# Starting the layer stage inside the last group of a graph attention kernel

## What was changed

The layer stage is no longer a stage of its own. Chunk `ch` may be finished once item `final_items(ch)` is added (790, 797, 804, ... of 832), since no later item can reach its blocks; chunks 0 and 1 are complete before the last group's own sums. VectorE, ScalarE and TensorE each get one fixed sequence in which the pieces of the last group (scans, weights, sums, adds) and the chunks alternate. With it come: scaled copies in other memory (`q_all` and `onehot`), other PSUM banks, chunk loads before the last store of the base rows, the last group's weights as one exponential and copies on ScalarE, whole batches weighed at once instead of items, and the normalisation of chunks 0 to 5 on ScalarE (`Identity` with scale and shift) instead of VectorE. The arithmetic is otherwise the same.

```diff
-        h3 = Space(onehot, 2 * G * P)
-        anb = [h3.take(NB * CN).rearrange("p (b n) -> p b n", b=NB) for _ in range(2)]
+        assert s3.at <= G * 2 * D and NB * CN <= min(BLOCKS * D, G * P)
+        anb = [Space(t, NB * CN).take(NB * CN).rearrange("p (b n) -> p b n", b=NB) for t in (q_all, onehot)]
+        last_weights = fwd
...
+        TURN_BANKS = (0, 2)
+        OUT_BANKS = ((3, 1), (6, 7))
+        def parts_of(ch):
+            return ((0, 3), (3, CB)) if ch < 3 else ((0, CB),)
+        def parts_before(ch):
+            return sum(len(parts_of(c)) for c in range(ch))
+        def final_items(ch):
+            return min(TILES + ch * CB + CB - 1, GROUPS * G)
...
+            def weigh_last(b):
+                g = GROUPS - 1
+                if b == 0:
+                    dve.wait_ge(s_last_weights, 1)
+                dve.wait_ge(s_item_sums, g * 2 * NBATCH + 2 * (b - WR) + 2)
+                rows = rows_of(1, b)[:, :, D:2 * D]
+                o, l0 = b // (IL // 4) * H * IL, b % (IL // 4) * 4
+                each = last_weights[:, o:o + H * IL].rearrange("p (h l) -> p l h", h=H)[:, l0:l0 + 4, :]
+                v.tensor_tensor(wv[:, b % WR, :, 0:D].rearrange("p u (h k) -> p u h k", h=H),
+                                rows.rearrange("p u (h k) -> p u h k", h=H),
+                                each.unsqueeze(3).broadcast_to([P, 4, H, DK]), ALU.mult).then_inc(s_weighted, 1)
...
-            def products3(ch, par):
-                ag = agg[:, bass.ds(ch * (CB * W), CB * W)].rearrange("p (c w) -> p c w", c=CB)
+            def factors(ch):
+                dve.wait_ge(s_added, final_items(ch))
+                ag = agg[:, ch * CB * W:(ch + 1) * CB * W].rearrange("p (c w) -> p c w", c=CB)
                 chained(v.tensor_scalar(rden, ag[:, :, D:W], 1e-30, None, ALU.max), s_factors, ch * V3, 1)
                 chained(v.reciprocal(rden, rden), s_factors, ch * V3, 2)
-                cab = ca[:, bass.ds(ch * (CB * NB), CB * NB)].rearrange("p (c b) -> p b c", b=NB)
-                chained(v.tensor_tensor(factor[par], rden.unsqueeze(1).broadcast_to([P, NB, CB, H]),
+                cab = ca[:, ch * CB * NB:(ch + 1) * CB * NB].rearrange("p (c b) -> p b c", b=NB)
+                chained(v.tensor_tensor(factor[ch % 2], rden.unsqueeze(1).broadcast_to([P, NB, CB, H]),
                                         cab.unsqueeze(3).broadcast_to([P, NB, CB, H]), ALU.mult),
                         s_factors, ch * V3, V3)
+            def part(ch, k):
+                ag = agg[:, ch * CB * W:(ch + 1) * CB * W].rearrange("p (c w) -> p c w", c=CB)
+                if k == 0 and ch == 0:
+                    dve.wait_ge(s_edge_queries, GROUPS * NBATCH)
+                if k == 0 and ch == 1:
+                    dve.wait_ge(s_item_sums, (GROUPS - 2) * 2 * NBATCH + -(-NB * CN // (2 * P)))
+                if k == 0 and ch >= 2:
+                    dve.wait_ge(s_products_turned, (ch - 1) * CB)
+                c0, c1 = parts_of(ch)[k]
+                for b in range(NB):
+                    pr = v.tensor_tensor(anb[ch % 2][:, b, c0 * D:c1 * D].rearrange("p (c h k) -> p c h k", c=c1 - c0, h=H),
+                                         ag[:, c0:c1, 0:D].rearrange("p c (h k) -> p c h k", h=H),
+                                         factor[ch % 2][:, b, c0:c1].unsqueeze(3).broadcast_to([P, c1 - c0, H, DK]),
+                                         ALU.mult)
+                pr.then_inc(s_products_made, 1)
...
-            def normalise(ch, par):
+            def inverse(ch):
                 dve.wait_ge(s_deviation, ch + 1)
                 v.reciprocal(rstd, rstd).then_inc(s_inverse_deviation, 1)
                 dve.wait_ge(s_inverse_deviation, ch + 1)
-                after(dve, s_stored, ch, 16, 0)
-                for c in range(CB):
-                    v.tensor_scalar(yo[:, c * D:(c + 1) * D], y[par][:, c * D:(c + 1) * D],
-                                    mv[:, c, 0:1], rstd[:, c:c + 1], ALU.subtract, ALU.mult)\
-                        .then_inc(s_normalised, 1)
+                v.scalar_tensor_tensor(shift, mv[:, :, 0], -1.0, rstd, ALU.mult, ALU.mult).then_inc(s_shift, 1)
...
+            g = GROUPS - 1
+            late = adding(g - 1, ADDS[0] + ADDS[1])
+            scans, carried, tops, differences = maxima(g, 1, GROUPS // 2 - 1)
+            batches = [adding(g, (2 * b, 2 * b + 1)) for b in range(NBATCH)]
+            def batch(b):
+                for add in batches[b]:
+                    add()
+            v.memset(eps, EPS)
+            late[0]()
+            late[1]()
+            factors(0)
+            part(0, 0)
+            scans()
+            late[2]()
+            late[3]()
+            part(0, 1)
+            carried()
+            late[4]()
+            late[5]()
+            tops()
+            late[6]()
+            late[7]()
+            differences()
+            factors(1)
+            part(1, 0)
+            part(1, 1)
+            late[8]()
+            late[9]()
+            residual(0, 0)
+            weigh_last(0)
+            rescale(g)
+            weigh_last(1)
+            batch(0)
+            factors(2)
+            part(2, 0)
+            inverse(0)
+            part(2, 1)
+            weigh_last(2)
+            batch(1)
+            weigh_last(3)
+            batch(2)
+            residual(1, 1)
+            factors(3)
+            inverse(1)
+            part(3, 0)
+            weigh_last(4)
+            batch(3)
+            weigh_last(5)
+            batch(4)
+            residual(2, 0)
+            factors(4)
+            inverse(2)
+            part(4, 0)
+            weigh_last(6)
+            batch(5)
+            weigh_last(7)
+            batch(6)
+            residual(3, 1)
+            factors(5)
+            inverse(3)
+            part(5, 0)
+            batch(7)
+            residual(4, 0)
+            factors(6)
+            inverse(4)
+            part(6, 0)
+            residual(5, 1)
+            inverse(5)
+            dve.wait_ge(s_shift, CHUNKS - 1)
+            dve.wait_ge(s_normalised, (CHUNKS - 2) * CB)
             finish(CHUNKS - 1, 0)
...
-            store_pair(PAIRS - 1)
...
+            sp.wait_ge(s_weighted, (GROUPS - 2) * NBATCH + 4)
+            sp.wait_ge(s_base_stored, 16 * (GROUPS - 4))
             load(0, 0)
             load(1, 1)
+            store_pair(PAIRS - 1)
+            sp.wait_ge(s_base_stored, 16 * PAIRS)
...
+            def last_exponentials():
+                act.wait_ge(s_maxima, (GROUPS - 1) * MX + MX_DIFF)
+                a_.activation(last_weights, diff, ACT.Exp).then_inc(s_last_weights, 1)
+            def copy_weights(b):
+                g = GROUPS - 1
+                act.wait_ge(s_last_weights, 1)
+                act.wait_ge(s_item_sums, g * 2 * NBATCH + 2 * (b - WR) + 2)
+                o, l0 = b // (IL // 4) * H * IL, b % (IL // 4) * 4
+                each = last_weights[:, o:o + H * IL].rearrange("p (h l) -> p l h", h=H)[:, l0:l0 + 4, :]
+                a_.activation(wv[:, b % WR, :, D:W], each, ACT.Copy).then_inc(s_weights, 1)
...
+            def normalise(ch, par, cs):
+                act.wait_ge(s_shift, ch + 1)
+                after(act, s_stored, ch, 16, 0)
+                hold(act)
+                for c in cs:
+                    a_.activation(yo[:, c * D:(c + 1) * D], y[par][:, c * D:(c + 1) * D], ACT.Identity,
+                                  bias=shift[:, c:c + 1], scale=rstd[:, c:c + 1]).then_inc(s_normalised, 1)
+            NORMS = {5: (0, 2), 6: (2, 4), CB: (4, CB)}
+            SECOND_NORMS = {6: (0, 3), CB: (3, CB)}
+            LAST_NORMS = {3: (0, 2), 4: (2, 4), 5: (4, CB)}
+            def stage3(ch, norms, weights, root=3):
+                par = ch % 2
+                for c in range(1, CB if ch == CHUNKS - 1 else CB + 1):
+                    if c < CB:
+                        copy_products(ch, par, c)
+                    else:
+                        copy_products(ch + 1, 1 - par, 0)
+                    if c == root:
                         deviation(ch - 1)
+                    if c in norms:
+                        normalise(ch - 1, 1 - par, range(*norms[c]))
+                    if c in weights:
+                        copy_weights(weights[c])
+            carry_terms(GROUPS - 1)
+            for c in range(CB - 1):
+                copy_products(0, 0, c)
+            last_exponentials()
+            copy_weights(0)
+            copy_weights(1)
+            copy_products(0, 0, CB - 1)
+            rise_exp(GROUPS - 1)
+            copy_weights(2)
+            copy_weights(3)
+            copy_products(1, 1, 0)
+            stage3(1, SECOND_NORMS, {4: 4, CB: 5}, root=4)
+            stage3(2, NORMS, {4: 6, CB: 7})
+            for ch in range(3, CHUNKS - 1):
+                stage3(ch, NORMS, {})
+            stage3(CHUNKS - 1, LAST_NORMS, {}, root=2)
...
+            def multiply(ch, c):
+                par = ch % 2
+                if c == 0:
```

(138 more changed lines are left out.)

6 lines of the change are left out of this document (1 added, 5 removed).

## What the kernel has to compute

```python
k, q, v = (_decomp(x, node_type, w_comp, w_basis) for each of k, q, v)   # [n, H, DK]
kt = einsum('nhi,thij->tnhj', k, relation_att)[edge_type, src]
e = (q[dst] * kt).sum(-1) * relation_pri[edge_type] * scale
ex = exp(e - segment_max(e, dst)[dst])
a = ex / segment_sum(ex, dst)[dst]
vt = einsum('nhi,thij->tnhj', v, relation_msg)[edge_type, src]
agg = segment_sum(a[..., None] * vt, dst).reshape(n, DH)
out = relu(_decomp(agg, node_type, w_comp_a, w_basis_a) + x @ loop_weight + bias)
return layernorm(x + out)
```

## Where the time went without the edit

| | |
|---|---|
| median of 3 runs | 1372.42 us (1368.87 to 1373.59) |
| the profiled execution, time | 1369.63 us |
| its span in the profile | 1367.9 us |
| busy: TensorE, VectorE | 1070.5 us (78%), 1003.1 us (73%) |
| busy: ScalarE, GpSimd | 786.9 us (58%), 891.3 us (65%) |

### One profiled run, no edit

The page is one execution under the profiler, slowest core; times in us unless marked ns, Lnnn a source line. Parts: engine busy times, 40 slices in busy tenths (PEclk is TensorE's granted clock), DMA queues, the critical chain, the costliest instruction groups (busy, mean ns, idle before and its releaser), DMA issues.

```text
span 1367.9 us, 30242 instructions
## 1 busy us (share of the span) xinstructions
PE 1070.5 (78%) x6847; PEld 879.3 (64%) x6848; DVE 1003.1 (73%) x2909; ACT 786.9 (58%) x2221; POOL 891.3 (65%) x930
## 2 busy tenths in 40 slices
PE   6999999677777677777777677777777687776798
PEld 3545554567666566666776666666766676665798
DVE  6797748687778676767767676776767677676797
ACT  3777767666666564656555565654555665451244
POOL 3566727767777777777777777777777777772000
PEclk9999989988888887888778888987778888786799
DMA  6989785334434444444434444433443443433043
GB/s 189 371 322 366 302 320 149 107 110 117 120 114 117 114 118 119 116 114 118 117 109 116 120 116 115 117 113 115 116 117 113 120 116 111 116 112 95 2 124 104
DMA packets 109636, 194.50 MB, mean 142 GB/s; under 512 B 23353, under 2 KB 75412, under 8 KB 103196
## 3 DMA queue, kind: packets, MB, share of 16 engines
q0 software_dynamic: 41680, 113.71, 29.1%
q1 hardware_dynamic: 65868, 78.84, 16.5%
q10 hardware_dynamic: 1920, 0.36, 0.2%
HBM read 134.15 MB, written 59.48 MB: 142 GB/s over the span
## 4 chain that ended last, share of the span: by engine, by line
POOL 32%; PE 27%; issue 20%; DVE 12%; DVEq 5%; ACT 2%; DMA 2%; POOLq 1%; ACTq 0%; SPq 0%
POOL kv L1292 32%; PE pb L1622 6%; DVE agg L766 3%; PE pb L1643 3%; PE pb L1693 3%; PE pb L1900 3%; DVEq L737 3%; PE pb L1787 3%; PE pb L1735 2%; PE pb L1878 2%; DMA kv<-table,idx_now 1%; DVE work L721 1%; PE pb L1724 1%; PE pb L1897 1%; DVE kv L471 1%
## 5 line engine op out<-in xcount | busy, mean ns | idle before, releaser
L1292 POOL DMA_INDIRECT kv<-table,idx_now x832 | 790.4, 950 | 288.2 <-issue 248.3
L766 DVE TENSOR_TENSOR agg<-agg,pb 128x136 f32 x832 | 242.1, 291 | 202.0 <-issue 74.0
L1787 PE MATMUL pb<-work,onehot 128*128 128x136 f32 x1664 | 327.2, 329 | 76.1 <-DVE agg L766 41.5
L1787 PEld LDWEIGHTS pb<-work,onehot 128*128 128x128 f32 x1664 | 272.5, 229 | 96.9 <-issue 72.6
L1735 PE MATMUL pb<-q_all,work 128*128 x1664 | 265.5, 311 | 0.6 <-ACT work L1434 0.2
L1434 ACT ACTIVATE work<-pb 128x512 f32<-128x512 f32 x208 | 123.6, 594 | 238.9 <-PE pb L1724 238.2
L1421 ACT ACTIVATE work<-lane,neg_lane 128x128 f32<-128x128 f32 x800 | 252.9, 389 | 0.0
L1735 PEld LDWEIGHTS pb<-q_all,work 128*128 128x128 f32 x1664 | 241.7, 222 | 7.5 <-issue 6.4
L1724 PE MATMUL pb<-ident,onehot 128*128 128x128 f32 x832 | 155.1, 317 | 58.3 <-ACT onehot L1428 53.2
L613 DVE TENSOR_TENSOR work<-kv,pb 128x512 f32<-128x512 f32 x208 | 142.2, 684 | 69.0 <-DMA kv<-table,idx_now 46.5
L1724 PEld LDWEIGHTS pb<-ident,onehot 128*128 128x128 f32 x832 | 108.5, 160 | 82.6 <-ACT onehot L1428 74.6
(11 more groups left out here) (214 smaller groups left out, 1283.7 us busy)
## 6 DMA issues: line engine op xcount, KB each, us to landing
table<-kv SPq DMA_DIRECT2D x49, 1024.0 KB, 5.6
kv<-table,idx_now POOLq DMA_INDIRECT x832
seg<-item_bias SPq DMA_DIRECT2D x52, 64.0 KB
kv<-base_rows SPq DMA_DIRECT2D x7, 448.0 KB, 4.6
kv<-in_x_dram SPq DMA_DIRECT2D x8, 384.0 KB, 5.6
pair<-in_x_dram SPq DMA_DIRECT2D x24, 128.0 KB
base_rows<-pair SPq DMA_DIRECT2D x24, 128.0 KB
onehot<-in_x_dram SPq DMA_DIRECT2D x7, 384.0 KB
```

The lines of the kernel that those rows point to most:

```text
L766: v.tensor_tensor(a, a, PB[banks[i // 2 % len(banks)]][:, (i % 2) * 256:(i % 2) * 256 + W], ALU.add).then_inc(s_added, 1)
L1292: pool.indirect_dma_start(out=kv[:, o:o + 2 * D], out_offset=None, in_=table, in_offset=bass.IndirectOffsetOnAxis(ap=idx_now[par][:, i:i + ...
L1787: mm = t_.matmul(PB[banks[k % len(banks)]][:, u * 256:u * 256 + W], onehot[:, o:o + P], wv[:, b % WR, h * 2 + u, :], start=True, stop=True)
```

## A guess before measuring

TensorE was taken to bound the layer stage: from 1275, 65 us of blocks and 8 us of sums end at 1348 against 1359.6. The ideal 12 us less 4 us for waits and clock gave 8 us: 1364 us, range 1353 to 1373.

## Timing with the edit

The edit hardly moved the run time (+0.5%).

The changed kernel took 1378.23 us (1375.5 to 1379.77, 10 runs) against 1372.31 us (1368.49 to 1373.59, 10 runs): a ratio of 1.005 with the interval 1.0037 to 1.0062. It is 5.9 us slower. The profiled execution took 1375.61 us.

The account below looks back on a forecast made before the run.

Parts of the forecast that it names:

- what bounds the two stretches: Layer stage: TensorE-bound, 1.55 us a block at clock 1.00; last group's chain: TensorE waiting, 37 matmuls in 10 us.
- Chunk 0 ran inside the chain as forecast: Last group's scans: chunk 0, 7 blocks and 10.8 us of TensorE, leaves the end and runs there.
- the last group's sums slipped: Start of the last group's sums: from 1262.52 to about 1277, because VectorE first does products of chunks 0 and 1.
- The ideal gain: End of the layer stage: 12 us, from TensorE ending at 1348 if it never waits, against 1359.6.
- the term for waits and the clock: Merged layer stage: two nearly full engines in fixed order cost waits and clock; 4 us off the 12 us.
- The forecast's way to the other side: Layer stage: interleaving starves TensorE, clock 0.80 to 0.85, 73 us of work take 87 or more; 1377 us; slower: chance 0.10.
- The tail of about 8 us stays: End of the kernel, behind the layer stage: the remaining stretch of about 8 us was to stay unchanged.
- the allowance of 4 us: Merged layer stage: 4 us taken off the ideal gain of 12 us for waits and a falling clock.

## Looking back

### Why the prediction was wrong

**The outcome.** 8 us faster was forecast (1364 us); the kernel became 5.9 us slower (1378.23 against 1372.31 us). The main cause is a ring of waits between the fixed orders of three engines, which closes three times, in chunks 2, 3 and 4. TensorE waits for ScalarE's copies, these stand behind a square root, which waits for VectorE's residual, which stands behind adds that wait for sums of the last group that TensorE has only just made. Each time ScalarE waits 6.2 us in front of the square root and TensorE 3.5 us for the copies behind it, and TensorE then runs part of the next matmuls at half clock. With nothing changed but VectorE's order, the residual of a chunk ahead of the adds of a batch, the kernel took 1369.68 us, 4.3 us under the kernel before: a gain of 10.2 us. Cutting two of the three rings at another engine, by making TensorE's sums one chunk earlier, gave 1367.56 us, 3.4 us under the kernel before. (Every kernel is compared with the kernel before on its own chip.)

**Right: what bounds the two stretches.** The layer stage was bound by TensorE, 1.55 us a block at the full clock, and TensorE stood half idle in the last group's chain. Chunk 0 ran inside the chain as forecast, chunk 1 began at 1273.8 us, and the last group's sums slipped to 1280.9 us (forecast 1277). From there TensorE had 66 to 67 us of work and could have ended at 1347 or 1348, as forecast. The ideal gain was sized too small all the same: 12 us come of setting 1348 against 1359.6, where the last block's transposes start; in the kernel before TensorE's last matmul ends at 1362.3, so it was 14 to 15 us.

**Wrong: the term for waits and the clock.** The step that failed was "two nearly full engines in a fixed order cost waits ... I take 4 us off". It measured 18 to 19 us: TensorE ended at 1366.1 and not at 1347 or 1348. 11.5 us were stops, 10.6 of them for ScalarE's copies, and 6.2 to 6.8 us the clock, which the windows from 1300 to 1350 us show at 0.77 to 0.92. The 4 us were a guess about load, with no wait named; most of the loss did not come from load. The same work with the residual ahead of the adds had 0.3 us of these waits for ScalarE, and clock 1.00 from 1270 to 1360 us. The ring could have been read from the diff, for example at the third place: adds of batch 6 wait for sums behind block 2 of chunk 4, the residual of chunk 3 stands behind those adds, the square root behind the residual, copy 4 of chunk 4 behind the square root. In the kernel before, no engine's layer stage had such a foreign piece in it, so nothing in its profile shows that wait. The Trainium skill, "PSUM — Partial Sum Buffer", section "Engine vs sequencer instructions", says that the queues of ScalarE, VectorE and GpSimd are strictly first in, first out. The trace agrees: while ScalarE stood 6.2 us in front of a square root, the copy behind it was held, though the transposes that it reads were done about 4.6 us before it began (1313.5 and 1318.1 us).

**Half right: the clock.** The forecast's way to the other side was that interleaving starves TensorE and the clock stays at 0.80 to 0.85, 1377 us. The time is near, and the clock did fall; but it came so near partly by luck. From the last group's sums to TensorE's last matmul the clock was 0.92 on the mean, not 0.80 to 0.85, and most of the loss was stops. Nor does the clock go with small pieces: with the sums made one chunk earlier it was 1.00 from 1270 to 1360 us, in as fine an interleaving. It goes with the three stops, for all three kernels that keep them (the changed one, the one with block numbers read late, the one with an output buffer of its own) lack the same 6.8 us of full clock from 1300 to 1350 us. The two kernels that have the residual first and the block numbers late keep one longer wait, 2.9 us for scaled copies, and lack 1.7 us. The Trainium skill, "TensorE: Matmul & The Clock Gate", section "HAM oscillation — how this bites in real kernels", describes a kernel whose waits between pieces of work put the clock back to half, so that each piece begins slowly. The changed kernel agrees: behind a stop of 3.45 us eight matmuls took 2.07 us, and 1.06 us at the full clock. But it did not happen behind each stop: in the kernel with the sums made earlier, which keeps one ring, the clock was 1.00 behind a stop of the same 3.45 us. What decides it is open.

**Missed: the register loads.** The list of all the last group's adds is built ahead of the scans, so VectorE reads 32 more block numbers into registers before its first instruction behind the loop of the groups: 4.91 us idle against 1.96. The forecast had no term for it. With these reads moved to the adds of each batch the gap was 1.90 us and the kernel took 1375.79 us, 4.0 us gained by the medians and 2.3 us by the trace. The reads are part of why the sums began at 1280.9 and not at 1277.

**Missed: the tail.** "The tail of about 8 us stays" was wrong by 1.8 us. The normalisation of chunk 5 moved to ScalarE, among the copies of the last chunk, so it is stored later, and the last chunk waits 2.19 us for the one output buffer. With an own buffer the stretch from TensorE's end to the end was 5.6 us again and not 7.4. The time alone, 1375.77 us, does not resolve this against the changed kernel; the trace does.

**The sum closes.** In the traces the stretch from the end of the loop of the groups to the end of the kernel grew from 119.9 to 125.8 us: 4.2 us because TensorE ends later, 1.8 us at the output. The ideal is 14.8 us less (99.5 against 114.3 us from the loop's end to TensorE's last matmul, by the estimate of 66 us), stops and clock are 19.0 us more, the output 1.8 us: +6.0, where the times say +5.9. So close an agreement is more than single traces promise.

**Luck in the repaired kernel.** With the residual first, block numbers late and an own output buffer together the kernel took 1363.1 us, 7.8 us under the kernel before, so the written order had spent 14 us. That this meets the forecast 8 us is partly luck: two terms were off, in opposite ways. The ideal gain was 14 to 15 us and not 12, and even here TensorE loses 6.4 us in stops behind the start of the sums and up to 1.7 us by the clock, twice the allowance of 4 us.

### What to carry to other kernels

When two pipelines are merged into one fixed order on several engines, follow for each wait what stands in front of it on the engine that must answer, through all engines, and look for a way back to where you began: the loss of a ring is not seen in the busy shares, and an allowance by load says nothing of it. An add that waits for another pipeline belongs behind work that is ready, not in front of it: that order alone was worth 10.2 us here. A small late piece on another engine, such as the square root ahead of the copies, is a likely second place to cut; no run moved it. Reads of runtime block numbers into registers are work of the engine too; keep them out of the head of a critical chain.

### What the runs showed of the hardware that was not expected

- Reading a block number into a register cost VectorE about 0.094 us each, in which the profile shows the engine idle with no releaser ("issue"): 4.91 to 4.92 us with 42 reads, 1.90 to 1.96 us with 10.
- The same stop of TensorE, 3.45 us, was followed by a lower granted clock in one kernel (eight matmuls in 2.07 us; 0.77 in the next window) and not in another (1.16 us; 1.00).
- The part ahead of the changed code, the same program in all, ended up to 5.6 us apart in the profiled executions (1247.7 to 1253.3 us). Differences of a few us are better read from tails than from spans.
